# Edge tables by 99 indirect DMAs under the projections, and mixture-of-experts rows moved by indirect DMAs

### What is the reference?

```python
# block 0, graph attention: an additive mask from the edges (the last edge of a cell wins)
w = softplus(edge_type_weights)
mask = full((N, N), -inf).at[src, dst].set(w[edge_type - 1])
mask[i, i] = where(isneginf(mask[i, i]), w[3], mask[i, i])
q2, k2, v2 = heads(q @ wiq.T + biq), ...            # q = x @ wq.T + bq, and so on
attn = softmax(q2 @ k2.T / 8 + mask); out = (attn @ v2) @ wo.T + bo
# block 0, feed-forward: weights and rows quantised in blocks of 32 to a 6-bit float grid
out = quantised(x) @ quantised(weight).T + bias
# blocks 1 and 2, graph layers: sums over all edges, so the number of edges of each cell
# block 1, feed-forward: 8 experts, top 2, capacity 120 rows
exp_batches = einsum('nec,nd->ecd', sec_mask, xt)
h = gelu(einsum('ecd,edh->ech', exp_batches, c_fc) + fc_bias)
exp_out = einsum('ech,ehd->ecd', h, c_proj) + proj_bias
out = einsum('nec,ecd->nd', cb_weight, exp_out)
# block 3, graph layer: the edge weights of each cell summed, normed by row and column sums
```

### What was edited?

The key comparisons run in 33 groups of three edge tiles among the units of the projections, which start at once. The one-hot products are gone: the edges of 128-edge tile t go to one of three tables in DRAM by an indirect DMA that adds three values for each edge (weight sum, count, type code) at the row of its cell; per table each waits for the one before. At the end of the projections the tables are loaded, and weights and counts are merged on GpSimd, the mask by VectorE in three parts. VectorE quantises all 16 chunks of `wf`, in 11 steps instead of 13. In the mixture of experts x normalised is stored in DRAM, the rows of an expert are fetched by an indirect DMA with the token numbers of its slots, results are scaled with the slot's probability and added to x in DRAM by an indirect DMA, and x is loaded back after the last expert.

```diff
+TABS = 3
+PER = ET // TABS
+BATCHES = ((0, 4), (4, 12), (12, 22), (22, PER))
+BATCH_UNIT = (3, 7, 12, 18)
...
-    QFRONT, QSTEPS = 5, 13
+    QSTEPS = 11
...
@@ sync
-        sp.wait_ge(sem("mask_done"), 1)
...
+        sp.wait_ge(lo_done, unit_of("wiv") + 8)
+        sp.wait_ge(unit_used, unit_of("wv") + 8)
+        for r in range(TABS):
+            sp.wait_ge(sem(f"edge_added{r}"), 16 * PER)
+        for nt in range(NT):
+            for r in range(TABS):
+                sp.dma_start(tabs[TABS * nt + r][:],
+                             edge_tab[r][nt * P * N:(nt + 1) * P * N, :].rearrange("(p n) o -> p n o", p=P)) \
+                    .then_inc(sem(f"tab_in{nt}"), 16)
+        sp.wait_ge(sem("w_merged"), NT)
+        sp.wait_ge(sem("codes_merged"), NT)
+        square("wo", a["wo"])
...
+        sp.wait_ge(moe.sem("added"), 16 * EXPERTS)
+        for nt in range(NT):
+            sp.dma_start(x[:, nt, :], sum_tab[nt * P:(nt + 1) * P, :]).then_inc(sem(f"x_back{nt}"), 16)
...
@@ gpsimd
-        for i, c in enumerate(SHARED):
-            pool.wait_ge(sem("wq_front"), i + 1)
-            for step in range(QFRONT, QSTEPS):
-                quant_step(pool, link, step, *weight_chunk(c), fused=False)
-            pool.engine_nop().then_inc(sem("wq_done"), 1)
-        pool.wait_ge(sem("tab_zero"), 16)
-        pool.wait_ge(sem("cells_ready"), 2)
-        for t in range(ET):
-            pool.indirect_dma_start(edge_tab, bass.IndirectOffsetOnAxis(ap=cell[:, t:t + 1].bitcast(U32), axis=0),
-                                    ew_sum[:, t:t + 1], None, bounds_check=TABLE - 1, compute_op=ALU.add) \
-                .then_inc(sem("edge_added"), 16)
-            pool.wait_ge(sem("edge_added"), 16 * (t + 1))
+        for b, (first, end) in enumerate(BATCHES):
+            pool.wait_ge(sem("cells_ready"), b + 1)
+            for i in range(first, end):
+                for r in range(TABS):
+                    t = table_tile(i, r)
+                    if i:
+                        pool.wait_ge(sem(f"edge_added{r}"), 16 * i)
+                    pool.indirect_dma_start(edge_tab[r],
+                                            bass.IndirectOffsetOnAxis(ap=cell[:, t:t + 1].bitcast(U32), axis=0),
+                                            vals[:, t, :], None, bounds_check=TABLE - 1, compute_op=ALU.add) \
+                        .then_inc(sem(f"edge_added{r}"), 16)
...
+        def rows_of(e):
+            return bass.IndirectOffsetOnAxis(ap=slot_tok[0:CAP, e:e + 1].bitcast(U32), axis=0)
+        def gather_rows(e):
+            pool.indirect_dma_start(x_rows[0:CAP, :], None, row_tab, rows_of(e), bounds_check=N + P - 1) \
+                .then_inc(moe.sem("rows_in"), 16)
...
+        gather_rows(0)
+        pool.wait_ge(sem("slots_ready"), 2)
+        for e in range(EXPERTS):
+            pool.wait_ge(moe.sem("g_pe"), 2 * e + 2)
+            gather_rows(min(e + 1, EXPERTS - 1))
...
+            pool.wait_ge(moe.sem("y"), 2 * e + 3)
+            pool.indirect_dma_start(sum_tab, rows_of(e), y_sb[0:CAP, :], None, bounds_check=N + P - 1,
+                                    compute_op=ALU.add).then_inc(moe.sem("added"), 16)
+            pool.wait_ge(moe.sem("added"), 16 * (e + 1))
@@ vector
+        def quantise(steps):
+            for c, i in weight_steps[quantised[0]:quantised[0] + steps]:
+                quant_step(dve, link, i, *weight_chunk(c))
+            quantised[0] = min(quantised[0] + steps, len(weight_steps))
...
-        one_hots(0, GROUP_A)
...
-        one_hots(GROUP_A, ET - GROUP_A)
...
+        def key_unit(u):
+            if u % 4 == 3:
+                name, hi, lo, bias = (("wq", pair_hi[1], pair_lo[1], "bq"), ("wk", pair_hi[2], pair_lo[2], "bk"),
+                                      ("wiq", None, None, None))[u // 8]
+                if hi is not None:
+                    t_half(name, u % 8 // 4, hi, lo, bias_cols[bias])
+            for s in (2 * u - 2, 2 * u - 1):
+                if 0 <= s < PER:
+                    compare_group(s)
+            if u in BATCH_UNIT:
+                edge_batch(BATCH_UNIT.index(u))
+            lo_upto(u + 5)
...
+        mask_rows(0)
         chunk_scores(0)
+        mask_rows(1)
         for c in range(CHUNKS):
...
+            if c == 0:
+                mask_rows(2)
...
-            shared_weight(1)
...
@@ tensor
-        add_edges(0, GROUP_A)
...
-        add_edges(GROUP_A, ET - GROUP_A)
...
+        def key_slot(u):
...
+            for s in (2 * u - 2, 2 * u - 1):
+                if 0 <= s < PER:
+                    if s >= 2:
+                        earlier_weights(s - 2)
+                    keys_of(s)
...
-        t_stage("wq", pair_hi[0], pair_lo[0], None)
+        t_stage("wq", pair_hi[0], pair_lo[0], None, ready="t0", bank_free=bank_free((None, "wq")), after=key_slot)
+        t_stage("wk", pair_hi[0], pair_lo[0], None, bank_free=bank_free(("wq", "wk")), after=key_slot)
...
             for kind, j in L.blocks:
                 if kind == "U":
                     up(j)
-                    if j == 0:
-                        combine(L, e, range(4), first)
-                    else:
+                    if j == 0 and first:
+                        combine(L, e, range(4))
+                    elif j:
                         turn(j - 1)
...
-                        if not last:
-                            gather(L, e + 1)
```

More of the change, by code:

```diff
@@ L129, in new @@
         return place(name, region(int(np.prod(shape[1:])) * size), shape, dt)
-    raw = [new(f"raw{i}", [P, 2, D], F32) for i in range(RAW)]
+    RAW_AT = region(RAW * 8 * D)
+    raw = [place(f"raw{i}", RAW_AT + 8 * D * i, [P, 2, D], F32) for i in range(RAW)]
     w_hi = [new(f"w_hi{i}", [P, D], F32R) for i in range(SPL)]
@@ L140, in program @@
     att_mask = place("att_mask", XR, [P, NT, N], F32)
-    wq_t = [place(f"wq_t{i}", XR + 4608 + 2048 * i, [P, HALF], F32) for i in range(3)]
-    counts = new("counts", [P, NT, N], F32)
+    COUNTS = region(4 * NT * N)
+    counts = place("counts", COUNTS, [P, NT, N], F32)
     ident = new("ident", [P, P], F32)
@@ L153, in program @@
     row_sel = place("row_sel", ROWS, [EXPERTS, EXPERTS, P], F32)
-    wq_own = [place(f"wq_own{i}", ROWS + 2048 * i, [P, HALF], F32) for i in range(2)]
+    wq_t = [place(f"wq_t{i}", ROWS + 2048 * i, [P, HALF], F32) for i in range(2)]
     bias_cols = {n: new("bc_" + n, [P, KT], F32) for n in ("bq", "bk", "bv", "biq", "bik", "mu_r", "mu_k")}
@@ L213, in program @@
[L213 to L219, removed]
@@ new lines, in program @@
+    KEYS = XR + 4608
+    src_rows = place("src_rows", KEYS, [ET, P], F16)
+    dst_rows = place("dst_rows", KEYS + 256, [ET, P], F16)
+    ident_h = place("ident_h", KEYS + 512, [P, P], F16)
+    ident_n = place("ident_n", KEYS + 768, [P, P], F16)
+    same_key = place("same_key", KEYS + 1024, [P, 3, TABS, P], BF16)
+    vals = place("vals", XR + 10752, [P, ET, 3], F32)
+    w_out = [place(f"w_out{i}", KEYS + 1536 * i, [P, N], F32) for i in range(NT)]
+    zero_tab = place("zero_tab", PB[1], [P, TABLE // P], F32)
@@ L225, in program @@
+    sel_a = [place(f"sel_a{i}", PB[1] + 1536 * i, [P, N], F32) for i in range(NT)]
+    sel_b = [place(f"sel_b{i}", PB[1] + 1536 * (NT + i), [P, N], F32) for i in range(NT)]
+    bit_0 = place("bit_0", PB[1] + 1536 * 6, [P, N], I32)
+    bit_1 = place("bit_1", PB[1] + 1536 * 7, [P, N], I32)
+    tabs = [place(f"tab{j}", RAW_AT + 4608 * j if j < 7 else PB[0] + 4608 * (j - 7), [P, N, 3], F32)
+            for j in range(NT * TABS)]
     q2T = place("q2T", F0, [P, KT, N], F32)
@@ L280, in program @@
     wt_u = place("wt_u", WF + 9216, [P, NT, N], F32)
-    ew_parts = new("ew_parts", [P, ET, 3], BF16)
-    ew_sum = new("ew_sum", [P, ET], F32)
+    ew_parts = new("ew_parts", [P, ET, 4], BF16)
     cell = new("cell", [P, ET], I32)
     spare = new("spare", [P, 1], F32)
[L285 to L289, removed]
+    spare_i = new("spare_i", [P, 1], I32)
+    take_f = [place(f"take_f{i}", PB[2] + 8192 + 1536 * i, [P, NT, CAP], F32) for i in range(2)]
+    tok = new("tok", [P, EXPERTS, NT, 3], F32)
+    tok_i = new("tok_i", [P, NT], I32)
+    slot_tok = new("slot_tok", [P, EXPERTS], I32)
+    slot_prob = new("slot_prob", [P, EXPERTS], F32)
+    slot_free = new("slot_free", [P, EXPERTS], F32)
+    spare_row = new("spare_row", [P, 1], F32)
+    row_tab = nc.dram_tensor("row_tab", [N + P, D], F32, kind="Internal").ap()
+    sum_tab = nc.dram_tensor("sum_tab", [N + P, D], F32, kind="Internal").ap()
+    edge_tab = [nc.dram_tensor(f"edge_tab{r}", [TABLE, 3], F32, kind="Internal").ap() for r in range(TABS)]
+    w_tab = nc.dram_tensor("w_tab", [CELLS, 1], F32, kind="Internal").ap()
     raw3 = [raw[(PIECE["ffn3"] + i) % RAW] for i in range(RAW)] \
@@ new lines, in _, with small @@
+        for tab in (row_tab, sum_tab):
+            sp.dma_start(tab[N:N + P, :], zero_tab[:, 0:D]).then_inc(sem("tab_zero"), 16)
+        def small(dst, src):
+            sp.dma_start(dst, src).then_inc(in_small, 16)
```

(184 more changed lines are left out.)

495 lines of the change are left out of this document (201 added, 294 removed).

### What did one profiled run look like?

One profiled execution on the slowest core, in us unless ns is written; L12 is line 12 of the kernel. 1 busy time (PEld: TensorE's weight loads), 2 busy tenths in 40 slices (PEclk: granted clock), 3 DMA queues, 4 the chain that ended last, 5 costly groups with the idle time before them and its releaser, 6 DMA issues.

```text
span 2246.4 us, 27942 instructions
## 1 busy us (share of the span) xinstructions
PE 2020.8 (90%) x9185; PEld 1442.4 (64%) x9185; DVE 1592.2 (71%) x2483; ACT 1040.7 (46%) x1596; POOL 418.4 (19%) x251
## 2 busy tenths in 40 slices
PE   3999999677887999999999999998978787999998
PEld 2557999335453677777777777776657554545553
DVE  5787798976755789898898989898353666353342
ACT  2001333443022587787778787876243222243231
POOL 0000599964434323240000000000000000000000
PEclk7699999898988999999999999998989897999999
DMA  5001433112121599998889888987213133999997
GB/s 178 0 0 72 155 133 129 38 38 38 25 67 0 192 340 329 337 330 324 335 308 360 306 336 333 338 334 290 75 46 115 38 131 112 363 376 399 375 359 306
DMA packets 97836, 469.67 MB, mean 209 GB/s; under 512 B 25984, under 2 KB 28544, under 8 KB 53472
## 3 DMA queue, kind: packets, MB, share of 16 engines
q1 hardware_dynamic: 78632, 467.07, 55.1%
q0 software_dynamic: 14256, 0.06, 1.6%
q10 hardware_dynamic: 4872, 1.55, 0.4%
HBM read 466.42 MB, written 2.21 MB: 209 GB/s over the span
## 4 chain that ended last, share of the span: by engine, by line
PE 77%; DVE 12%; DMA 4%; issue 3%; ACT 3%; ACTq 1%; DVEq 0%; SPq 0%
PE bank L347 17%; PE bank L348 16%; PE bank L349 16%; PE bank L2151 7%; DMA raw<-in_w_up 3%; PE bank L1802 2%; PE bank L1803 2%; PE bank L1908 2%; DVE w_lo L342 2%; PE bank L1953 2%; PE bank L353 1%; PE bank L354 1%; PE bank L1700 1%; DVE w_lo L492 1%; PE bank L2072 1%
## 5 line engine op out<-in xcount | busy, mean ns | idle before, releaser
L342 DVE TENSOR_TENSOR w_lo<-raw,w_hi 128x1024 fp32r<-128x1024 f32 x616 | 742.9, 1248 | 204.0 <-ACT w_hi L337 193.1
L337 ACT ACTIVATE w_hi<-raw 128x1024 fp32r<-128x1024 f32 x612 | 630.6, 1056 | 542.8 <-PE bank L349 531.9
L641 POOL DMA_INDIRECT edge_tab<-ew_sum,cell x99 | 195.2, 1971 | 335.7 <-DMA edge_tab<-ew_sum,cell 334.7
L347 PE MATMUL bank<-w_hi,hid_hi 128*120 128x512 f32 x512 | 209.8, 410 | 4.1 <-DVE w_lo L342 2.7
L347 PE MATMUL bank<-w_hi,xe_hi 128*120 128x512 f32 x512 | 203.1, 397 | 1.5 <-DVE xe_lo L1449 1.5
L348 PE MATMUL bank<-w_lo,hid_hi 128*120 128x512 f32 x512 | 202.0, 394 | 0.0
L349 PE MATMUL bank<-w_hi,hid_lo 128*120 128x512 f32 x512 | 201.6, 394 | 0.0
L349 PE MATMUL bank<-w_hi,xe_lo 128*120 128x512 f32 x512 | 201.5, 393 | 0.0
L348 PE MATMUL bank<-w_lo,xe_hi 128*120 128x512 f32 x512 | 201.3, 393 | 0.0
L492 DVE TENSOR_TENSOR w_lo<-raw,w_hi 128x1024 fp32r<-128x1024 f32 (+1 forms) x92 | 98.6, 1096 | 129.3 <-ACT w_hi L487 129.2
L2151 PE MATMUL bank<-raw,act_sb 128*64 128x512 f32 (+1 forms) x704 | 164.3, 621 | 11.5 <-DVE x_res L1471 11.5
(11 more groups left out here) (383 smaller groups left out, 3648.1 us busy)
## 6 DMA issues: line engine op xcount, KB each, us to landing
raw<-in_c_fc SPq DMA_DIRECT2D x128, 1024.0 KB, 5.0
raw<-in_c_proj SPq DMA_DIRECT2D x128, 1024.0 KB, 5.7
raw<-in_w_down SPq DMA_DIRECT2D x80, 1024.0 KB, 9.0
raw<-in_w_up SPq DMA_DIRECT2D x40, 1024.0 KB, 10.9
raw<-in_w SPq DMA_DIRECT2D x10, 1024.0 KB, 6.0
raw<-in_wq SPq DMA_DIRECT2D x4, 1024.0 KB, 8.0
raw<-in_wk SPq DMA_DIRECT2D x4, 1024.0 KB, 4.9
wf<-in_wf SPq DMA_DIRECT2D x1, 4096.0 KB, 14.8
```

The lines of the kernel that those rows point to most:

```text
L337: act.activation(w_hi[u % SPL][:], raw[n % RAW][:, u % 2, :], ACT.Copy).then_inc(hi_done, 1)
L342: dve.tensor_tensor(w_lo[u % SPL][:, 0:w], raw[(u // 2) % RAW][:, u % 2, 0:w], w_hi[u % SPL][:, 0:w].bitcast(F32), ALU.subtract).then_inc( ...
L347: pe.matmul(o, lh, rh, start=start, stop=False)
L641: pool.indirect_dma_start(edge_tab, bass.IndirectOffsetOnAxis(ap=cell[:, t:t + 1].bitcast(U32), axis=0), ew_sum[:, t:t + 1], None, bounds_ ...
```

### How fast was the old version?

| | us |
|---|---|
| time, median of 3 runs (lowest, highest) | 2244.76 (2242.56, 2245.05) |
| the profiled execution's own time | 2248.17 |
| its span in the trace | 2246.4 |
| TensorE (PE) busy in it | 2020.8 (90%) |
| VectorE (DVE) busy | 1592.2 (71%) |
| ScalarE (ACT) busy | 1040.7 (46%) |
| GpSimd (POOL) busy | 418.4 (19%) |

### Did it help?

New time over old: 0.9431, so faster.

| | before | after |
|---|---|---|
| time, median (lowest, highest), us | 2243.78 (2242.56, 2245.05) | 2116.0 (2115.06, 2117.07) |
| ratio, 95% interval | | 0.9431 (0.9414 to 0.9447) |
| profiled execution, its span, us | 2248.17, 2246.4 | 2115.06, 2113.3 |

The kernel is 127.8 us faster. On a second chip it took 2113.5 us where the kernel before took 2246.27, ratio 0.9401 (0.9372 to 0.943).

A forecast was written before the change was run, and what follows sets the result against it. TensorE's order was taken to bound up to 405 us, and TensorE to be busy for 100.07 of 102 us in the experts. Sum: 2245 - 118 (attention start) - 9 (VectorE work) - 31 (experts) = 2087 us, range 2045 to 2135.

The forecast's parts named there:

- Start of attention: Before attention: projections take 36 + 215 + 21 = 272 us, attention starts near 287 us instead of 405, 118 us less.
- Overlap of the comparisons: In the projections: the key comparisons' 42.0 us of TensorE time at clock 0.50 becomes about 21 us at full clock.
- The chain of DMAs ends inside the projections: Beside the projections: 99 indirect DMAs to three tables, 33 rounds of about 6 us from about 53 us, end near 255 us.
- No overlap of the DMAs as the way to a slower kernel: Edge tables: 99 DMAs of 5.37 us end at 585 us, attention waits, about 2385 us; chance of slower 0.06.
- Attention and the feed-forward's quantising 9 us shorter: In attention and FFN quantising: shorter VectorE work gives another 9 us.
- VectorE would stay just under TensorE: Beside the projections: VectorE takes over GpSimd's weight quantising, no longer beside a busy GpSimd, and stays just under TensorE's time.
- Experts: In the eight experts: 24 matmuls of 0.223 us go from each, 43 us; 12 us back, net 31 us.
- the DMA share leaves room: In the experts: the DMA share of 0.87 leaves room for the change.
- Entry and end: Around the experts: first row fetch, and last scatter with the reload of x, lie exposed, an estimated 12 us back.

### Why was the prediction right in its sum, and where its steps missed?

The main cause: attention starts 115.8 us earlier, because the 104 us of one-hot products on TensorE (from 86 to 190 us of the kernel before) are gone and 99 indirect DMAs beside the projections take their place. With the edge part alone (edge tables by DMA, comparisons among the projections, quantising on VectorE), the experts left as before, the kernel took 2135.6 us where the kernel before took 2247.06 on the same chip: 111 us of the 133 that the whole change brings there. The experts' DMAs bring the other 22.

**Start of attention: right to 4 us, by misses that cancel.** Forecast were 118 us less, a start near 287 us; VectorE read the first scores at 291.0 us instead of 406.8, and at 287.1 in a trace on a second chip. But the forecast had the projections end at 272 us and 15 us behind them for table loads and mask. They ended at 266.9 us, and 24.1 us followed, since the chain of DMAs ended too late and the first third of the mask took 13.1 us beside GpSimd's merges. That the two meet near 287 us is luck.

**Overlap of the comparisons: mis-sized.** The prediction put the comparisons, 50 us by themselves, at 21 us among the projections, a gain of 29 us. With the comparisons put back ahead of the projections, all else as in the changed kernel, it took 2122.8 us where the changed one took 2113.5 on the same chip. So laying them under the projections brings 9 us: v, the last projection result that VectorE writes, comes 15 us earlier, but then the chain of DMAs and the mask, not the projections, set the start of attention. What the change gains at the start it gains by leaving the one-hot products out: 111 less 9 us is 102, and they took 104.

**The chain of DMAs ends inside the projections: missed.** Forecast were 33 rounds of 6 us from 53 us, an end near 255 us. It began 9 us later, at 61.8 us, ran at 2.08 us for each DMA ((267.4 - 61.8) / 99, so 6.2 us a round) and landed its last at 270.4 us, 3.5 us behind v; then came 6.4 us of table load and 13.1 us of mask. With only 33 of the 99 DMAs issued VectorE read the first scores at 279.1 us, 8 us earlier than in the changed kernel on the same chip: 2.3 us of it by an earlier start of the mask, 5.7 by a first third of the mask in 7.4 us instead of 13.1, as GpSimd's merges were nearly over. The whole kernel took 2107.9 us for 2113.5, which is within the noise.

**No overlap of the DMAs as the way to a slower kernel: the mechanism held, the size was too big.** With all 99 in one chain the kernel took 2322.8 us in the one execution made, over the time before. The forecast of 2385 us took 5.37 us a link from the kernel before; a link measured 4.23 us.

**Attention and the feed-forward's quantising 9 us shorter: wrong.** This stretch, from the first scores read to the first feed-forward product, grew by 6.8 us. The step that failed is that VectorE would stay just under TensorE. It takes over GpSimd's quantising, does not finish it beside the projections, and does the rest, four of the 16 chunks and part of a fifth, between the weight splits of `wo` (390 to 433 us): from the first scores to the first row scale of the feed-forward's input it took 151.0 us, before the change 141.2, and with those steps left out 139.4. The whole time of that last kernel, 2112.7 us, does not show this gain; why is open. Only the quantising of x itself became shorter, 10.5 us for 13.5 from the first row scale to the first product.

**Experts: the mechanism right, the net 24 us in the traces instead of 31.** TensorE's busy time fell by 44.4 us, as counted (24 matmuls of 0.223 us in eight experts are 43 us). But "the DMA share leaves room" failed in part: the share rose from 0.89 to 0.95, and ScalarE, which makes the first part of each weight split, waited 38.3 us for weight loads between 760 and 1400 us, 9.6 us before the change. TensorE in turn waited 8.2 us for VectorE's part of the splits there, 2.6 us before. Its own idle time in the eight experts grew by 7.0 us, so they became 37.4 us shorter. That the fuller DMA queues cause this idle time is read from the trace; it wasn't tried by itself. Entry and end cost 9.3 and 4.4 us, 13.7 us against the 12 forecast. The chain of waits in the kernel after tells what they are:

```profile
631.33 8.58 PE bank L2047 x42
...
1424.81 6.55 DMA sum_tab<-y_sb,slot_tok
...
1432.22 5.90 DMA x_res<-sum_tab
```

At the entry the token lists of the seven later experts (42 matmuls, 8.58 us) stand in TensorE's order ahead of the first expert's transposes. At the end the scatter into DRAM and the load of x take 6.55 and 5.90 us in a row.

The gain was forecast about 30 us too large (2087 us forecast, 2116.0 measured): by the traces 16 us from the stretch that should have become 9 shorter and became 7 longer, 7 from the experts, 2 from the start of attention; the medians' gain is 5 us below the traces'.

### What carries over to other kernels?

When a stage is taken out of an engine's order, price the new chain that replaces it link by link, from issue to landing, and ask how many run at once: here three tables made 2.08 us of a link of 4.23 us, and that alone parted a gain of 6% from a loss of 3% (the loss by one execution). Work that is laid under a stage bound by the same engine gains only up to the next limit: comparisons with 42 us of TensorE time brought 9. And work moved from a slow engine to a busy one reappears where that engine is the limit next, here between the splits of `wo`.

### What was not expected of the hardware?

VectorE's predicated copies, which write only where a mask is not zero, were slow beside GpSimd's merges of the same tables. The timeline of VectorE in the kernel after, first, second and third part of the mask (start us, us; in brackets the idle time before it and what ended it):

```profile
277.90 2.65 DVE L1215 COPY_PREDICATED tab<-tab 128x384 f32<-128x384 int32 x1 [8.92 <-DMA tab<-edge_tab]
...
284.89 1.64 DVE L1219 COPY_PREDICATED sel_a<-bit,type_sp 128x384 f32<-128x384 int32 x1
...
297.83 0.59 DVE L1219 COPY_PREDICATED sel_a<-bit,type_sp 128x384 f32<-128x384 int32 x1
...
302.27 1.44 DVE L1215 COPY_PREDICATED tab<-tab 128x384 f32<-128x384 int32 x1
...
306.00 0.59 DVE L1219 COPY_PREDICATED sel_a<-bit,type_sp 128x384 f32<-128x384 int32 x1
```

The same copies took 2.65 and 1.64 us while GpSimd ran, 1.44 and 0.59 us after it; the first part of the mask took 13.1 us, the third 6.1 (302.3 to 308.4). In the second part the change falls where GpSimd's last merge ends, at 297.5 us. The Trainium skill, SBUF — State Buffer, section Who interferes with whom, has it that a VectorE instruction with two inputs in SBUF contends with a GpSimd instruction that reads SBUF. The trace agrees, with these numbers. An instruction with one input was slow there as well: the test of one bit of the table took 1.33 us in the first part and 0.41 in the third.

The issue of an indirect DMA on GpSimd hardly depended on VectorE: 1.73 us in the mean beside VectorE's work, 2.58 at most. With all 99 in one chain it was 1.69 us in the mean of the first 44, beside VectorE's work, and 1.54 us (86.09 us for 56) in 216 us in which VectorE did nothing. The same page of the Trainium skill, in the same section, warns that GpSimd's making of such a DMA can be starved by a VectorE instruction; here the difference was 0.2 us in the mean.
